# Four cross-attention layers on one core: where ScalarE evicts the transposed finished rows in the second attention layer's loop

## The chip, the cores and the metric

One core of a Trainium2 chip runs the kernel. The metric is the device time of one execution in microseconds. A measurement of this kernel can tell about 0.2% (0.8 us) from no change.

## What is computed

Four cross-attention layers follow one another on x (16 x 64 x 256) with one context of the same shape. The code below numbers them 0 to 3, and the change is in layer 2, in the part that the code runs as its second loop of eight-slot trips. What matters of the reference is that layer:

```python
h = jnp.concatenate([x, latents], axis=1)
q = (latents @ q_w + q_b).reshape(b, k_len, NH, DH)
kv = (h @ kv_w + kv_b).reshape(b, p + k_len, NH, DH, 2)
attn = jnp.einsum('bkhd,bnhd->bhkn', q, kmat) / DH      # 16 heads of 16
attn = softmax(where(full_mask, attn, -inf))
attn_out = (attn @ v) @ out_w + out_b + residual
out = rmsnorm(attn_out, postnorm_w)                     # the finished rows
out = gelu(out @ mlp_w1 + mlp_b1) @ mlp_w2 + mlp_b2
return out + residual
```

Behind it comes layer 3, attention with 32 query heads and 8 key heads, and a layer norm.

## The kernel before

The 1024 tokens are eight tiles of 128. A **trip** of layer 2 works on two tiles (u = 0 and 1), and there are four trips: trip 0 is written out, trips 1 and 2 are one loop body, trip 3 is written out. All five engines run their own program of the same trips, each trip being eight **slots** (k = 0 to 7), and they meet at semaphores only. The order of the work on an engine is the order of the lines in its function `slot(i, k)`, written by hand; the engine takes its instructions in that order. Slots 0 to 3 and 4 to 7 do the same for the two tiles, so a trip is two **halves**.

On TensorE (the `slot` from L1237), a half is this row of work, with the line of its instructions: scores (L1179), `turn` (L1188, which transposes 128 x 512 exponentials), `out_project` (L1220) of the tile that was attended in the half before, values (L1205), turn, `project_keys` (L1141), scores, turn, `project_queries` and `stream` (L1154, L1167), values, turn, `project_values` (L1161), and `turn_y` (L1231), which transposes the finished, normalised rows of a tile into bank 7 of PSUM. `turn_y(i, 0)` stands in slot 7, the last thing of trip i, and `turn_y(i - 1, 1)` in slot 3.

On ScalarE (the `slot` from L1507), each slot has an exponential pass `exps(i, k + 3)` (L1489) and an eviction of transposed P `keep_turned(i, k + 2)` (L1495). Slots 0 and 4 have besides `keep_values` (L1478) and `keep_y` (L1504). `keep_y` waits for `turn_y`, evicts its two 128 x 128 blocks from bank 7 into yT, scaled, and signals `yT_kept`. In slots 2 and 6 there is `squares` (L1499), from which GpSimd (L1033, L1035) and VectorE (L1681) make the normalised rows that `turn_y` takes.

`out_project` writes into the same bank 7. That is why it waits for the eviction of the tile before:

```python
pe.wait_ge(att_made[u], i + 1)
if u or not is_first(i):
    pe.wait_ge(yT_kept[1 - u], i + u)
```

So in slot 0 of trips 1, 2 and 3, and in slot 4 of trips 1, 2 and 3, `out_project` needs a `keep_y` of the same slot; in slot 4 of trip 0 it needs none. VectorE's part in a half is two maxima (L1651), four subtractions (L1660), the softmax's reciprocal and product (L1667, L1669), the residual (L1676), the normalised rows (L1681) and a blend of keys (L1645). GpSimd masks keys (L1007) and adds biases (L1028, L1029).

The multi-layer perceptron of layer 2 (L1301, L1316) runs after all trips, and layer 3 (L1350 and on) behind it.

Of the kernel before, what the change touches and what calls it, by code (L numbers as in the profile page):

```python
# [68 lines left out]
def is_first(i):  # L69
    return isinstance(i, int) and i == 0  # L70


def is_last(i):
    return isinstance(i, int) and i == TRIPS - 1
# [22 lines left out]
def build(nc, a, out):  # L97
    ctx = ExitStack()
    with ctx:
# [862 lines left out]
        with nc.Block() as block:  # L962
# [490 lines left out]
            def _(act):  # L1453
                act.wait_ge(zero2, 3)

                def keep_keys(i, u):
                    act.wait_ge(k2_made[u], i + 1)
                    if not is_first(i):
                        act.wait_ge(kz_made[u], KT * i)
                    for m in range(KT):  # L1460
                        last = nc.scalar.activation(keys2[:, u, m, :, :, :].rearrange("p b e s -> p (b e s)"),
                                                    b_kv2[:, m * H:(m + 1) * H], ACT.Identity, bias=l2_kb[:, m:m + 1])
                    last.then_inc(k2_kept[u], 1)

                def keep_queries(i, u):
                    act.wait_ge(x2tok_made[u], i + 1)
                    if not is_first(i):
                        act.wait_ge(s2_made[KT * u + KT - 1], i)
                    for m in range(KT):
                        last = nc.scalar.activation(q2[:, u, m, :, :].rearrange("p b s -> p (b s)"), b_q2[:, m * P:(m + 1) * P],  # L1470
                                                    ACT.Identity, bias=l2_qb[:, m:m + 1], scale=1.0 / L2_D)
                    last.then_inc(q2_kept[u], 1)

                def keep_values(i, u):
                    act.wait_ge(v2_made[u], i + 1)
                    act.wait_ge(ones2_made[u], i + 1)
                    for b in range(BT):
                        last = nc.scalar.mul(v2[:, u, b, :, 0:4:3, :],  # L1478
                                             b_kv2[:, b * H:(b + 1) * H].rearrange("p (h o d) -> p h o d", o=2, d=L2_D),
                                             ones2[:, u, b, 0, 0:1])  # L1480
                    last.then_inc(v2_kept[u], 1)

                def keep_stream(i, u):
                    act.wait_ge(x2tok_made[u], i + 1)
                    nc.scalar.copy(x_tok[:, SLOTS * i + u, :], b_x2).then_inc(x2tok_kept[u], 1)

                def exps(i, k):
                    act.wait_ge(s2_less[k % UT], reached(i, k))
                    nc.scalar.activation(sc[:, k, :, :], sc[:, k, :, :], ACT.Exp).then_inc(p2_made[k % UT], 1)  # L1489

                def keep_turned(i, k):
                    act.wait_ge(p2T_made[k % UT], reached(i, k))
                    if not is_first(i):
                        act.wait_ge(o2_made[k // UT], i)
                    nc.scalar.copy(pT[:, k, :, :], b_p2T.rearrange("p (r n) -> p r n", r=QUARTERS)).then_inc(p2T_kept[k % UT], 1)  # L1495

                def squares(i, u):
                    act.wait_ge(res_made[u], i + 1)
                    nc.scalar.activation(sq[:, u, :], res[:, u, :], ACT.Square, accum_out=ssq[:, u:u + 1]).then_inc(ssq_made[u], 1)  # L1499

                def keep_y(i, u):
                    act.wait_ge(yT_made[u], i + 1)
                    for k in range(KT):
                        last = nc.scalar.mul(yT[:, k, bass.ds((SLOTS * i + u) * P, P)], b_end2[:, k * P:(k + 1) * P],  # L1504
                                             l2_pw[:, k:k + 1])
                    last.then_inc(yT_kept[u], 1)
                def slot(i, k):  # L1507
                    after = not is_last(i)
                    if k + 3 < UNITS:
                        exps(i, k + 3)  # L1510
                    elif after:
                        exps(i + 1, k + 3 - UNITS)
                    if k + 2 < UNITS:
                        keep_turned(i, k + 2)
                    elif after:
                        keep_turned(i + 1, k + 2 - UNITS)
                    if k == 0:
                        keep_values(i, 1)
                    if k == 0 and not is_first(i):
                        keep_y(i - 1, 0)  # L1520
                    if k == 2 and not is_first(i):
                        squares(i - 1, 1)
                    if after and k == 2:
                        keep_keys(i + 1, 0)
                    if after and k == 3:
                        keep_queries(i + 1, 0)
                        keep_stream(i + 1, 0)
                    if after and k == 4:
                        keep_values(i + 1, 0)
                    if k == 4 and not is_first(i):  # L1530
                        keep_y(i - 1, 1)
                    if k == 6:
                        squares(i, 0)
                    if after and k == 6:
                        keep_keys(i + 1, 1)
                    if after and k == 7:
                        keep_queries(i + 1, 1)
                        keep_stream(i + 1, 1)

                def trip(i):  # L1540
                    if is_first(i):
                        keep_keys(i, 0)
                        keep_queries(i, 0)
                        keep_stream(i, 0)
                        keep_values(i, 0)
                        exps(i, 0)
                        keep_keys(i, 1)
                        exps(i, 1)
                        keep_queries(i, 1)
                        keep_stream(i, 1)  # L1550
                        keep_turned(i, 0)
                        exps(i, 2)
                        keep_turned(i, 1)
                    for k in range(UNITS):
                        slot(i, k)
# [315 lines left out]
```

## Time and profile before

| what | us |
|---|---|
| median of 3 runs (389.35 to 390.15) | 389.55 |
| the profiled execution, its own time | 389.25 |
| its span in the trace | 387.2 |
| TensorE busy | 334.7 (86%) |
| TensorE weight loads busy | 262.0 (68%) |
| VectorE busy | 227.4 (59%) |
| ScalarE busy | 179.0 (46%) |
| GpSimd busy | 110.4 (29%) |

A busy share is an average over stages. Layer 2's trips lie between about 128 and 224 us of the span, its perceptron from there to about 283, layer 3 from there to the end. The 2.05 us between the span and the execution's own time lie around the span. In the trace, a row of the waits says who was waited for and for how long in total; a row of the timeline gives the start, the time and what ended the idle time before it; the chain lists what released what, back from the end. Each of these puts a wait for several semaphores down to the one that came last.

### The profile page before, as it was taken

The page shows a single profiled execution, that of the slowest core. Times are in us where ns is not written, and L with a number is a line of the kernel's source. Part 1 is how long each engine was busy: PE and PEld are TensorE (multiplying, and loading weights), DVE is VectorE, ACT ScalarE, POOL GpSimd, SP SyncE. Part 2 cuts the span into 40 slices and gives each one's busy share as a digit, 9 for nine tenths or more (in the row PEclk, how much of TensorE's full clock was granted, in tenths as well). Part 3 has the DMA queues.
Part 4 walks back from the last instruction along what each step waited for, and adds up shares of the span by engine and source line. Part 5 has one row for each costly group of instructions (what it writes and reads, how often), then busy time and mean ns, then how long its engine had stood idle before and what let it go on. Part 6 is the DMA issues. An engine that isn't in the chain of part 4 may idle for free.

```text
span 387.2 us, 9969 instructions
## 1 busy us (share of the span) xinstructions
PE 334.7 (86%) x3856; PEld 262.0 (68%) x3856; DVE 227.4 (59%) x476; ACT 179.0 (46%) x466; POOL 110.4 (29%) x177
## 2 busy tenths in 40 slices
PE   4889978899959997987897699999999989889861
PEld 3678867799937776765675488888866656555440
DVE  4297886345524667555756440000256899999976
ACT  2455544255515656555655351231556534454430
POOL 3010140000013234414413231000046665576421
PEclk9999998999979999999999899999999999999986
DMA  5901099024401111011000000000000000000000
GB/s 143 330 30 55 27 269 139 0 56 82 111 0 41 45 42 42 14 32 41 0 0 3 2 2 27 2 0 0 29 0 15 17 14 14 31 14 14 15 15 27
DMA packets 25841, 16.84 MB, mean 43 GB/s; under 512 B 16080, under 2 KB 24272, under 8 KB 25808
## 3 DMA queue, kind: packets, MB, share of 16 engines
q1 hardware_dynamic: 25808, 16.38, 15.9%
q8 instruction: 23, 0.38, 0.4%
q14 instruction: 10, 0.08, 0.1%
HBM read 9.03 MB, written 1.05 MB: 26 GB/s over the span
## 4 chain that ended last, share of the span: by engine, by line
PE 43%; DVE 16%; issue 6%; ACT 4%; POOL 1%; DVEq 0%; POOLq 0%; ACTq 0%
PE psum L1316 7%; PE psum L1301 7%; PE psum L1188 4%; PE psum L1141 4%; DVE sc L1734 4%; PE psum L1205 4%; DVE rsum L1744 3%; PE psum L1161 3%; PE psum L1220 2%; PE psum L1179 2%; PE psum L1350 2%; DVE res L1752 2%; PE psum L1154 2%; DVE nmax L1738 2%; DVE res L1764 2%
## 5 line engine op out<-in xcount | busy, mean ns | idle before, releaser
L1099 POOL TENSOR_TENSOR sc<-sc,nmax 128x512 f32<-128x512 f32 x32 | 33.8, 1057 | 76.4 <-DVE nmax L1738 76.4
L1589 ACT ACTIVATE sc<-sc 128x512 f32<-128x512 f32 x32 | 20.2, 630 | 43.5 <-POOL sc L1099 43.3
L1495 ACT COPY pT<-psum 128x512 f32<-128x512 f32 x32 | 18.7, 585 | 39.9 <-PE psum L1188 39.9
L1651 DVE TENSOR_REDUCE nmax<-psum 128x8 f32<-128x1024 f32 x16 | 19.6, 1225 | 29.1 <-PE psum L1179 29.1
L1360 PEld LDWEIGHTS psum<-ident,sc 128*128 128x128 f32 x128 | 14.0, 140 | 30.4 <-ACT sc L1589 26.4
L1350 PE MATMUL psum<-k3z,qz 128*128 128x512 f32 x64 | 33.4, 609 | 0.5
L1799 DVE TENSOR_TENSOR x_tok<-psum,x_tok 128x256 f32<-128x256 f32 (+1 forms) x8 | 3.4, 425 | 45.7 <-PE psum L1316 45.7
L1565 ACT ACTIVATE gT<-psum,columns 128x256 f32<-128x256 f32 x32 | 13.4, 469 | 33.4 <-PE psum L1301 33.4
L1301 PE MATMUL psum<-yT,mlp_w 128*128 128x256 f32 (+1 forms) x128 | 28.6, 379 | 0.0
L1316 PE MATMUL psum<-mlp_w,gT 128*128 128x256 f32 x128 | 28.4, 379 | 0.0
L1360 PE MATMUL psum<-ident,sc 128*128 128x128 f32 x128 | 19.8, 277 | 9.4 <-ACT pT L1595 9.4
L1734 DVE TENSOR_TENSOR sc<-psum,ff_mask 128x512 f32<-128x512 f32 x32 | 21.9, 683 | 9.0 <-PE psum L1350 8.2
L1316 PEld LDWEIGHTS psum<-mlp_w,gT 128*128 128x128 f32 x128 | 24.2, 190 | 3.6 <-issue 0.5
L1301 PEld LDWEIGHTS psum<-yT,mlp_w 128*128 128x128 f32 x128 | 24.2, 190 | 3.2
L1738 DVE TENSOR_REDUCE nmax<-sc 128x8 f32<-128x512 f32 x32 | 22.0, 686 | 1.1
L1007 POOL TENSOR_TENSOR kz<-keys,columns 128x512 f32<-128x512 f32 x16 | 16.3, 1042 | 21.2 <-DVE keys L1645 21.2
L1489 ACT ACTIVATE sc<-sc 128x512 f32<-128x512 f32 x32 | 20.5, 641 | 3.9 <-DVE sc L1660 3.5
L636 ACT ACTIVATE p<-psum,nmax 128x256 f32<-128x256 f32 x32 | 14.8, 469 | 15.0 <-DVE nmax L773 15.0
L428 PE MATMUL psum<-mm,mn 128*128 128x256 f32 x64 | 18.7, 417 | 2.9 <-ACT mm L626 2.8
L1660 DVE TENSOR_TENSOR sc<-psum,nmax 128x512 f32<-128x512 f32 x32 | 20.6, 686 | 0.9
L1188 PE MATMUL psum<-ident,sc 128*128 128x128 f32 x128 | 20.8, 285 | 0.1
L1141 PE MATMUL psum<-ring,squares 128*128 128x256 f32 x64 | 17.1, 415 | 3.1 <-PEq L116 2.7
(166 smaller groups left out, 761.4 us busy)
## 6 DMA issues: line engine op xcount, KB each, us to landing
mlp_w<-in_mlp_w SPq DMA_DIRECT2D x2, 1024.0 KB, 9.3
ring<-hT SPq DMA_DIRECT2D x8, 256.0 KB, 2.4
squares<-in_squares SPq DMA_DIRECT2D x1, 1536.0 KB, 10.8
x_ring<-in_x SPq DMA_DIRECT2D x8, 128.0 KB, 2.2
c_ring<-in_ctx SPq DMA_DIRECT2D x8, 128.0 KB, 2.3
l_weights<-in_l_weights SPq DMA_DIRECT2D x1, 1024.0 KB, 5.4
c_ring<-hT SPq DMA_DIRECT2D x8, 128.0 KB, 2.3
x_ring<-hT SPq DMA_DIRECT2D x8, 128.0 KB, 2.3
```

What stands on the lines that cost most here:

```text
L1099: nc.gpsimd.tensor_tensor(s, s, spread(nmax[:, k % UT, :], 2, S), ALU.add).then_inc(s3_less_max[k % UT], 1)
L1141: last = nc.tensor.matmul(b_kv2[:, m * H:(m + 1) * H], l2_kw[:, k, m * P:(m + 1) * P], ring[:, u, k, :, :, :], start=(k == 0), stop=(k == ...
L1188: last = nc.tensor.transpose(b_p2T[:, r * P:(r + 1) * P], sc[:, k, r, :], ident[:, :])
L1301: last = nc.tensor.matmul(b_up[j][:, f * TOK:(f + 1) * TOK], mlp_w1[:, k, (2 * j + f) * P:(2 * j + f + 1) * P], yT[:, k, bass.ds(i * TOK, ...
L1316: last = nc.tensor.matmul(b_down[u][:, 0:H], gT[:, f, u * P:(u + 1) * P], mlp_w2[:, f, :], start=(f == 0), stop=(f == FT - 1))
L1350: nc.tensor.matmul(b_s3[k % 2][:, :], qz[:, u, m, b, :, :], k3z[:, u, b, :, :], start=True, stop=True)\
L1360: last = nc.tensor.transpose(b_p3T[:, h * P:(h + 1) * P], sc[:, k % UT, h, :], ident[:, :])
L1489: nc.scalar.activation(sc[:, k, :, :], sc[:, k, :, :], ACT.Exp).then_inc(p2_made[k % UT], 1)
L1589: nc.scalar.activation(sc[:, k % UT, :, :], sc[:, k % UT, :, :], ACT.Exp).then_inc(p3_made[k % UT], 1)
L1660: nc.vector.tensor_tensor(sc[:, k, :, :], b_s2[:, :, p * P:(p + 1) * P], spread(nmax[:, h, p:KVH:2], 2, P), ALU.add).then_inc(s2_less[k % ...
L1734: nc.vector.tensor_tensor(s, b_s3[k % 2][:, :].rearrange("p (h n) -> p h n", h=KVH), spread(ff_mask[:, BT * (SLOTS * i + u) + b, :], 1, KV ...
L1738: nc.vector.reduce_max(nmax[:, k % UT, :], s, AX.X, negate=True).then_inc(nmax3_made[k % UT], 1)
```

## The change

In ScalarE's `slot` of layer 2, the two calls of `keep_y` move to the head of the slot, ahead of `exps`, `keep_turned` and `keep_values`. Nothing else is changed.

```diff
                 def slot(i, k):
                     after = not is_last(i)
+                    if k == 0 and not is_first(i):
+                        keep_y(i - 1, 0)
+                    if k == 4 and not is_first(i):
+                        keep_y(i - 1, 1)
                     if k + 3 < UNITS:
                         exps(i, k + 3)
...
                     if k == 0:
                         keep_values(i, 1)
-                    if k == 0 and not is_first(i):
-                        keep_y(i - 1, 0)
...
-                    if k == 4 and not is_first(i):
-                        keep_y(i - 1, 1)
```

ScalarE's instructions at the head of slot 0 in the loop body (trips 1 and 2), as they stood before. `sc` are the scores and their exponentials, `pT` the transposed P, `v` the values, `yT` the transposed finished rows; ISA and REGISTER_ALU are register operations of the engine's sequencer, and those of L1504 compute where in yT a block goes; the first of the two carries the wait for `turn_y`.

```order
 L1489 ACTIVATE sc<-sc 128x512
 L1495 COPY pT<-psum 128x512
 L1475 REGISTER_ALU
 L1478 ACTIVATE v<-psum,ones 128x8x2x16 x2
-L1504 ISA
-L1504 ACTIVATE yT<-psum,columns 128x128
-L1504 ISA
-L1504 ACTIVATE yT<-psum,columns 128x128
 L1488 REGISTER_ALU
 L1489 ACTIVATE sc<-sc 128x512
```

The four rows of L1504 leave the place behind the values. This is where they go at the same head of slot 0, behind `keep_stream` (L1485) of slot 7:

```order
 L1485 COPY x_tok<-psum 128x256
 L64 UNCONDITIONAL_BRANCH
-L64 ISA
+L1504 ISA
+L1504 ACTIVATE yT<-psum,columns 128x128
+L1504 ISA
+L1504 ACTIVATE yT<-psum,columns 128x128
+L1488 ISA
 L1489 ACTIVATE sc<-sc 128x512
```

The register operation with its wait and both evictions stand ahead of the exponential of slot 0 now, and behind them a register operation for the exponential. Slot 4 of the loop body moves in the same way.

In the last trip, which is written out, the L1504 rows have no register operations. This is ScalarE in slots 3 to 5 of that trip before (each pair of L1489 and L1495 is one slot, and slot 4 is the pair ahead of L1504), from the exponential of slot 3 on:

```order
179 L1489 ACTIVATE sc<-sc 128x512
180 L1495 COPY pT<-psum 128x512
181 L1504 ACTIVATE yT<-psum,columns 128x128 x2
182 L1495 COPY pT<-psum 128x512
183 L1499 ACTIVATE sq,ssq<-res 128x256
```

And the same stretch of the changed kernel:

```order
179 L1504 ACTIVATE yT<-psum,columns 128x128 x2
180 L1489 ACTIVATE sc<-sc 128x512
181 L1495 COPY pT<-psum 128x512 x2
182 L1499 ACTIVATE sq,ssq<-res 128x256
183 L1504 ACTIVATE yT<-psum,columns 128x128 x2
```

The exponential and the eviction of slot 4 stand behind the eviction of the finished rows now. On TensorE, VectorE, GpSimd and the DMA queue no instruction moves.

## Rows read from the trace of the kernel before

**Rows 1.** The page's first line: span and instructions.
```profile
span 387.2 us, 9969 instructions
```

**Rows 2.** Waits of TensorE: line, waited for, total us, times, longest.
```profile
PE psum L1220 <- ACT yT L1504: 10.1, 5, 2.0
...
PE psum L1141 <- PEq L116: 2.7, 1, 2.7
PE psum L1231 <- DVE res L1681: 1.7, 2, 1.2
...
PE psum L1220 <- DVE attT L1669: 1.3, 1, 1.3
```

**Rows 3.** The chain over one stall (trip 1, slot 4): start us, us, what.
```profile
163.01 0.24 PE psum L1231 x2
163.24 0.62 PE psum L1179 x16
163.86 0.60 PE psum L1188 x4
...
164.61 0.07 ACTq L1504
...
164.97 0.84 ACT v L1478 x2
165.81 0.52 ACT yT L1504 x2
166.33 0.14 issue
166.47 0.67 PE psum L1220 x2
```

**Rows 4.** Timeline of TensorE, trip 0, second half, and trip 1's first `turn`: start, us.
```profile
138.81 0.66 PE L1188 MATMUL psum<-ident,sc 128*128 128x128 f32 x4
139.30 1.03 PE L1220 MATMUL psum<-squares,attT 128*128 128x256 f32 x4
...
141.29 0.66 PE L1188 MATMUL psum<-ident,sc 128*128 128x128 f32 x4
...
143.61 0.69 PE L1179 MATMUL psum<-kz,q 32*64 32x256 f32 x16
...
149.18 0.40 PE L1231 MATMUL psum<-ident,res 128*128 128x128 f32 x2
...
150.22 0.66 PE L1188 MATMUL psum<-ident,sc 128*128 128x128 f32 x4
```

**Rows 5.** The same timeline, trip 1, first half.
```profile
152.90 1.10 PE L1220 MATMUL psum<-squares,attT 128*128 128x256 f32 x4 [2.02 <-ACT yT L1504]
...
157.28 0.69 PE L1179 MATMUL psum<-kz,q 32*64 32x256 f32 x16
...
162.84 0.40 PE L1231 MATMUL psum<-ident,res 128*128 128x128 f32 x2
```

**Rows 6.** Timeline of ScalarE: trip 1, slot 4, and an eviction in trip 3.
```profile
162.56 0.66 ACT L1489 ACTIVATE sc<-sc 128x512 f32<-128x512 f32 x1
164.48 0.58 ACT L1495 COPY pT<-psum 128x512 f32<-128x512 f32 x1 [1.26 <-PE psum L1188]
...
215.92 0.63 ACT L1504 ACTIVATE yT<-psum,columns 128x128 f32<-128x128 f32 x2
```

**Rows 7.** Busy time of stretches: TensorE, weights, VectorE, ScalarE, GpSimd (x instructions); granted clock; DMA.
```profile
138.20:149.60 11.40, 11.38 (x210) 8.83 (x209) 8.12 (x13) 7.49 (x18) 4.42 (x9) 1.00 0.14 37
149.60:163.20 13.60, 11.58 (x212) 8.86 (x213) 8.09 (x13) 7.60 (x19) 4.77 (x11) 1.00 0.11 30
...
214.80:221.00 6.20, 4.91 (x78) 3.50 (x76) 2.18 (x3) 1.11 (x3) 0.16 (x1) 0.72 0.00 0
```

**Rows 8.** Timeline of the last trip, slot 4.
```profile
216.17 0.42 DVE L1669 TENSOR_TENSOR attT<-psum,rsum 128x256 f32<-128x256 f32 x1
...
216.69 1.89 PE L1220 MATMUL psum<-squares,attT 128*128 128x256 f32 x4 [1.29 <-DVE attT L1669]
```

## The prediction, made before the changed kernel ran

> **What bounds the kernel now.** I read the page first, then the waits of TensorE, then the chain over one stall, and last the timeline of TensorE beside that of ScalarE. The page gives the span [rows 1]; the 2.05 us between it and the execution's own 389.25 us stay as they are. Of all that TensorE waits for in the whole program, the costliest entry is `out_project` (L1220) on the eviction of the finished rows by ScalarE (L1504): 10.1 us in five waits, none over 2.02 us [rows 2]. The reader should see in the chain how such a wait comes about [rows 3]. `turn_y` ends at about 163.25 on TensorE. The eviction that it feeds starts at about 165.7 (it ends at 166.33 and takes 0.63) [rows 3, 6], because three things are queued ahead of it on ScalarE: the exponential, done by 163.22; the eviction of transposed P, which has to wait for a `turn` that ends at 164.46; and two evictions of values, 0.84 us. TensorE has nothing between the end of that `turn` and the signal, and stands still until 166.47. So the rows were ready to be evicted more than 2 us before they were, and ScalarE was idle for 1.26 us of that time [rows 6]. The chain runs through TensorE, ScalarE and back, which says that this wait is on the path.
>
> How large the whole price is can be read without a model, since the kernel has one half-trip with no such wait: the second half of trip 0, where `out_project` needs no eviction. From the start of `turn` in its first slot to the start of the next scores it takes 143.61 - 138.81 = 4.80 us [rows 4]. The same row of work in trip 1 takes 157.28 - 150.22 = 7.06 us [rows 4, 5]. The difference is **2.26 us**: 2.02 of idle and some 0.2 because the matmuls just behind the idle lose the overlap of their weight loads (`out_project` 1.10 us in place of 1.03). From those scores to `turn_y` the two halves are alike, 149.18 - 143.61 = 5.57 and 162.84 - 157.28 = 5.56 us, so nothing else differs. The free half also holds nearly the same load: 13 VectorE instructions in both, 18 against 19 on ScalarE, 9 against 11 on GpSimd, and TensorE busy 11.38 of 11.40 us [rows 7]. That is the strongest evidence here: a half without the stall runs at TensorE's own pace, and VectorE (8.1 us), ScalarE (7.6 us) and GpSimd (4.8 us) fit under it.
>
> **The change, part by part.** *The eviction moves to the head of slots 0 and 4.* It happens six times; five of the moved pairs are those waited for now, in slot 0 and 4 of trips 1 and 2 and slot 0 of trip 3. New time line for the one of [rows 3]: ScalarE comes to the wait at about 162.6, where it begins the exponential today [rows 6]; `turn_y` ends at about 163.25; and a ScalarE that stands waiting for TensorE starts 0.02 to 0.03 us later (a `turn` ends at 163.86 + 0.60 = 164.46, its eviction starts at 164.48) [rows 3, 6]. The two evictions take 0.63 us and the signal 0.14 [rows 3, 6]: 163.28 + 0.63 + 0.14 = 164.05. The `turn` ahead of `out_project` holds TensorE until 164.46, so 0.4 us are left over. I take the wait as gone: 5 x 2.26 = **11.3 us**.
>
> *The register operation.* In the loop body the wait sits on a register operation, ahead of the eviction. Before, it ran long ahead of its eviction, at 164.61 for one at 165.7, while ScalarE had other work [rows 3]. Now it runs only after `turn_y` has signalled. Its cost is between 0 and what separates the release of ScalarE at 164.48 from the instruction that follows the register operations at 164.97, 0.49 us [rows 3, 6]. The low end leaves the 0.4 us of slack; the high end makes `out_project` 0.1 us late, more if the weight load, which should begin some 0.1 us ahead of the matmul, has to wait too. I take 0.05 us for each of the four halves in the loop, **0.2 us**, nearer to the low end as the operation itself is 0.07 us.
>
> The Trainium skill (Perfetto Trace Analysis, Per-engine timelines) describes an instruction that only the sequencer handles as one where the sequencer waits for the semaphore itself and is free for the next instruction afterwards, while a ScalarE instruction waits in a queue with the sequencer already past it. By that rule nothing behind `keep_y` is prepared during the wait. The trace agrees so far that the L1504 register operation runs in ScalarE's sequencer, 0.07 us at 164.61 [rows 3]; with the rule the term is above zero, and without it the sum would be 11.3 us in place of 11.1.
>
> *What is moved back.* The exponential of slot 0 or 4 used to run at 162.56, under `project_values`. It now starts after the evictions, at about 163.85, and ends near 164.5. Its reader is the `turn` of the next slot. In the free half that begins 141.29 - 138.81, about 2.5 us after the first `turn` (`out_project` and the values stand between), here at 163.86 + 2.5 = 166.3 [rows 3, 4]; so 1.7 us are left and the cost is nothing. If that cover were gone, up to 1.3 us a half would be lost. The eviction of transposed P comes when its `turn` has ended, 164.48, as before, for the exponential is just done; at worst it is 0.1 us late, and its reader is that same later `turn`. The values evictions follow at 164.97 as before; their reader is `project_keys`, behind that `turn`. All DMAs, and the orders of VectorE and GpSimd, stay.
>
> *What is late next.* With the stall gone the half is TensorE's work, end to end. `out_project` also waits for the normalised attention, which the same wait covered up to now; the free half has it in time, with the same VectorE load.
>
> *Slot 4 of the last trip.* Here `out_project` waits for VectorE, not for the eviction: VectorE's product ends at 216.59 and TensorE starts at 216.69 [rows 8]. The eviction ends at 216.55 [rows 6], so moving it gains nothing while the product holds; the exponential and P behind it are read by a `turn` that stands behind `out_project` (1.89 us) and the values. No cost, no gain. The waits of 1.2 and 1.3 us there move earlier as a block [rows 2].
>
> **The sum.** 389.25 - 11.3 + 0.2 = 378.15 us against the profiled execution. The median stands 0.3 us above that execution, so I forecast **378.5 us**, 2.8% less. Everything after the trips starts 11.1 us earlier and depends on nothing with a fixed time: the DMA share is near zero by then.
>
> **The rivals.** *The signal comes a little late.* The slack of 0.4 us is small. If the register work costs its high end of 0.49 us in the loop, and the weight load waits with the matmul, some 0.35 us are lost in each of four halves: 1.4 us, **379.9 us**. For it speaks that nothing in the trace shows a register operation released by a semaphore; against it that the operation is 0.07 us.
>
> *The clock falls elsewhere.* In the last trip the granted clock is at its lower level, 1.2 in place of 2.4 GHz, for part of 214.8 to 221.0 (0.72 in the mean), after a stretch in which TensorE mostly waited [rows 7]. `out_project` takes 1.89 us there and 1.03 at the full clock [rows 4, 8], which is 0.86 us lost. The values behind it are nearly as long at the full clock (141.29 - 139.30 = 1.99 us for both) [rows 4], so I estimate the same loss for them, 1.7 us together. Which of the pauses near the end of layer 2 and in layer 3's last trip meets the lower level may come out otherwise when they lie 11 us earlier: this stretch may vanish, **376.8 us**, or another may join, **380.2 us**. The halves of the loop themselves show 1.00 with and without the stall, so nothing is won there. The Trainium skill (TensorE: Matmul & The Clock Gate, What's actually happening) has the reduced clock as the default that activity releases; by it, less idle can only help, and the sum would be lower or equal. The trace agrees at 1.00 throughout the loop.
>
> *Slower.* ScalarE takes its instructions in order, so a late head holds everything: if what follows the release at the head of slots 0 and 4 took not 0.03 us but as long as the longest wait for a sequencer in the trace, 2.7 us [rows 2], the eviction would be signalled at 163.25 + 2.7 + 0.78 = 166.73, 0.26 us later than today. Five times that is 1.3 us, **390.9 us**. It decides from 2.4 us of delay on. Against it: those 2.7 us occur once in the whole program, and the releases of the other ScalarE instructions take 0.03 us.
>
> *Nothing.* The gain would be eaten if the perceptron waited for something not moved. Its weights landed long before, and I see no such thing.
>
> **How the numbers follow.** My forecast gets 0.62, the late signal 0.17, the clock 0.08 for less and 0.08 for more, no change 0.02, slower 0.03. The range goes from the clock's low case to past its high case and the late signal, 376.6 to 380.9 us. That leaves out about 0.1 to 0.15. Faster by over 0.2% (0.8 us, about what a measurement of this kernel can tell from no change): 0.95; within: 0.02; slower: 0.03.
>
> **What would show it right or wrong.** Right: the entry of `out_project` on L1504 leaves TensorE's waits or falls below 1 us in all; the halves of trips 1 and 2 come to about 11.35 us each (a little more where the loop jumps back); the `turn` to scores distance is 4.80 us; ScalarE waits for `turn_y` at the head of slots 0 and 4, and for `turn` at `keep_turned` no longer than today. Wrong: a wait of `turn` on the exponential (the cover was not there), of `out_project` on VectorE's product (late next), of scores on GpSimd's keys, or a second stretch at the lower clock.

## The result, and the profile after

| | kernel before | changed kernel |
|---|---|---|
| median, us | 389.8 (389.35 to 390.15, 4 runs) | 376.9 (375.59 to 379.35, 4 runs) |
| ratio, 95% interval | | 0.9677 (0.9623 to 0.9731) |
| the profiled execution | 389.25 | 375.59 |
| its span | 387.2 | 373.5 |

The changed kernel is 3.2% faster, 12.9 us by the medians. The forecast was 378.5 us, 2.8%, in a range of 376.6 to 380.9. Run again with twelve more executions in two sittings, it gave 377.71 and 377.77 us, so the forecast is 0.7 to 1.6 us too high. The interval reaches 0.54% to each side, 2.1 us, so a median of this kernel does not tell 0.8 us from no change.

The page's first line and the waits of TensorE (line, waited for, total us, times, longest) answer to [rows 1] and [rows 2]:

```profile
span 373.5 us, 9971 instructions
```
```profile
PE psum L1360 <- ACT pT L1595: 9.4, 19, 2.1
...
PE psum L1141 <- PEq L116: 2.7, 1, 2.7
PE psum L1231 <- DVE res L1681: 1.7, 2, 1.2
...
PE psum L1220 <- DVE attT L1669: 1.2, 1, 1.2
```

The entry of `out_project` (L1220) on the finished rows (L1504), 10.1 us in five waits, is gone, and no other entry of layer 2's trips has grown. The chain over the place that answers to [rows 3], here trip 1, slot 0 (start us, us, what):

```profile
147.23 0.24 PE psum L1231 x2
147.47 0.02 issue
147.49 0.69 PE psum L1179 x16
148.18 0.59 PE psum L1188 x4
148.77 0.87 PE psum L1220 x4
149.64 1.03 PE psum L1205 x64
```

ScalarE no longer stands in the chain. TensorE goes from `turn` straight into `out_project`. The two engines side by side, from the timeline of all engines (start us, us, instructions):

```profile
147.07 0.40 PE L1231 MATMUL psum<-ident,res 128*128 128x128 f32 x2
...
147.62 0.62 ACT L1504 ACTIVATE yT<-psum,columns 128x128 f32 x2 [0.70 <-PE psum L1231]
...
148.11 0.66 PE L1188 MATMUL psum<-ident,sc 128*128 128x128 f32 x4
148.13 0.63 ACT L1489 ACTIVATE sc<-sc 128x512 f32<-128x512 f32 x1
...
148.61 1.03 PE L1220 MATMUL psum<-squares,attT 128*128 128x256 f32 x4
148.81 0.59 ACT L1495 COPY pT<-psum 128x512 f32<-128x512 f32 x1
...
152.91 0.69 PE L1179 MATMUL psum<-kz,q 32*64 32x256 f32 x16
```

From `turn` to the scores it is 152.91 - 148.11 = 4.80 us now, against 7.06 before [rows 4, 5]. ScalarE has the idle time instead, 0.70 us ahead of the eviction, where it costs nothing. The stretches that answer to [rows 7] (us, TensorE, weights, VectorE, ScalarE, GpSimd, granted clock, DMA):

```profile
147.50:158.80 11.30, 11.30 (x208) 8.80 (x208) 7.94 (x13) 7.84 (x19) 4.74 (x11) 1.00 0.13 36
158.80:170.50 11.70, 11.40 (x209) 8.83 (x209) 8.02 (x13) 7.94 (x20) 4.75 (x11) 1.00 0.14 37
```

A half is 11.3 us, all of it TensorE busy. The second has 0.4 us more; at its end the loop jumps back, and the scores behind the jump wait 0.30 us for GpSimd's masked keys (L1007). They do so in both kernels, at 177.12 before and at 170.50 after, so the change did not bring that wait.

**Where the time went.** I measure the trips between two matmuls that both kernels have: the `out_project` of trip 0 and the `turn_y` of the last trip's slot 3. Before, that is 214.52 - 139.30 = 75.22 us; after, 201.15 - 137.19 = 63.96 us. The five halves gave back **11.26 us**. The other 2.4 us of 13.66 between the two profiled executions lie outside: 2.11 us were already won at trip 0 (139.30 against 137.19), ahead of anything that the change touches. Before first, then after (same columns):

```profile
60.00:62.00 2.00, 2.00 (x9) 1.62 (x8) 0.71 (x2) 0.78 (x2) 0.00 (x0) 0.50 1.39 152
62.00:64.00 2.00, 2.00 (x12) 1.95 (x11) 1.04 (x4) 1.55 (x6) 0.00 (x0) 0.69 1.37 181
```
```profile
60.00:62.00 2.00, 1.75 (x15) 1.58 (x14) 1.40 (x5) 1.85 (x6) 0.00 (x0) 1.00 1.40 170
62.00:64.00 2.00, 2.00 (x18) 1.79 (x16) 1.27 (x4) 0.96 (x6) 0.00 (x0) 1.00 1.26 233
```

In layer 0 TensorE had just waited 3.42 us for VectorE in the one trace and 2.98 in the other, and only the first went down to the lower clock level, 1.2 GHz. That is chance of the execution, not the change: the changed kernel's own two later traces went down there too (0.57 and 0.50 in the mean of 60 to 62), and its first `out_project` stands at 137.19, 139.39 and 140.37 us in its three traces. What such differences come to in a whole execution is seen in the kernel before: 389.0 to 389.9 us at a mean granted clock of 0.969, 392.4 to 392.5 at 0.959 to 0.960.

### The profile page after: what moved, and what is told of

Read it like the earlier page. It is cut to its first block, busy times and chain, and to the rows that moved or that the text cites. A ratio compares the mean times of both kernels' runs of the same rounds, so it can differ in the third digit from the quotient of the medians.

```text
span 373.5 us, 9971 instructions
## 1 busy us (share of the span) xinstructions
PE 331.1 (89%) x3856; PEld 259.8 (70%) x3856; DVE 226.5 (61%) x476; ACT 180.1 (48%) x466; POOL 110.8 (30%) x177
## 4 chain that ended last, share of the span: by engine, by line
PE 44%; DVE 16%; issue 5%; ACT 2%; POOL 1%; DVEq 0%; POOLq 0%; ACTq 0%
PE psum L1301 7%; PE psum L1316 7%; PE psum L1188 5%; PE psum L1141 4%; DVE sc L1734 4%; PE psum L1205 4%; DVE rsum L1744 3%; PE psum L1161 3%; PE psum L1179 2%; PE psum L1350 2%; PE psum L1220 2%; DVE res L1752 2%; PE psum L1154 2%; DVE nmax L1738 2%; DVE res L1764 2%
## 5 line engine op out<-in xcount | busy, mean ns | idle before, releaser
L1495 ACT COPY pT<-psum 128x512 f32<-128x512 f32 x32 | 18.7, 585 | 22.2 <-PE psum L1188 22.1
L1489 ACT ACTIVATE sc<-sc 128x512 f32<-128x512 f32 x32 | 20.2, 632 | 4.9 <-DVE sc L1660 4.4
L1007 POOL TENSOR_TENSOR kz<-keys,columns 128x512 f32<-128x512 f32 x16 | 16.4, 1043 | 20.7 <-DVE keys L1645 20.7
L1141 PE MATMUL psum<-ring,squares 128*128 128x256 f32 x64 | 17.1, 416 | 3.1 <-PEq L116 2.7
```

Of the source, the lines that this page charges most:

```text
L1141: last = nc.tensor.matmul(b_kv2[:, m * H:(m + 1) * H], l2_kw[:, k, m * P:(m + 1) * P], ring[:, u, k, :, :, :], start=(k == 0), stop=(k == ...
```

## The experiments

The stretch in the third column is the one above, from trip 0's `out_project` to the last `turn_y` in a slot 3, from each kernel's own trace.

| kernel | median us (runs) | stretch us | waits on the finished rows |
|---|---|---|---|
| before | 389.41 to 390.12 (11 to 15) | 75.22 | 5 x 2.0 |
| changed, again | 377.71 (6) | 63.95 | none |
| changed, again beside the last three | 377.77 (6) | 63.94 | none |
| slot 0 alone | 383.35 (4) | 71.60 | 2 x 2.0 |
| slot 0 alone, pauses filled | 383.67 (4) | 68.66 | 2 x 0.7 |
| slot 4 alone | 388.37 (8) | 72.35 | 3 x 2.0 |
| evictions behind the exponential | 379.01 (4) | 63.95 | none |
| evictions behind transposed P | 386.53 (9) | 71.60 | 5 x 1.3 |
| changed, signal delayed | 379.22 (4) | 64.77 | none |
| changed, exponential late | 380.45 (4) | 64.76 | none |
| TensorE's order changed instead | 380.45 (4) | | 1 x 0.4 |
| changed, two pauses of trip 3 filled | 377.99 (4) | 64.11 | none |
| changed, more pauses filled | 375.23 (6) | 64.17 | none |

**1. The changed kernel again.** No edit.

> The changed kernel once more, nothing edited. Theory A (the change is worth 5 stalls of 2.26 us, and what the first measurement showed beyond that is where short stretches at TensorE's lower clock level fell): the median lies 11 to 12 us below the kernel before, near 378, its runs spread over some us, and the trace shows the distance from turn to scores at 4.80 us in all five halves whatever the total is. Theory B (the change wins something else besides, outside the five stalls): the median stays near 377, 12.9 us below, and the trace shows the same stretch of the program shorter each time.

377.71 us, ratio 0.9703 (0.9663 to 0.9743), 11.8 us below the kernel before in the same sitting. The stretch is 203.34 - 139.39 = 63.95 us, 0.01 from the first trace. Theory A holds: the trips repeat to 10 ns, and what is above or below 11.3 us moves from run to run. The executions went from 376.97 us at clock 0.970 to 381.15 at 0.955. At equal clock, 0.970, the two kernels stand at 377.0 to 377.9 and 388.2 to 389.8 us.

> The changed kernel once more, beside the three above on the same chip. Theory A: 377 to 378 us, 11 to 12.5 us below the kernel before; from the first out_project to turn_y of the last trip 63.95 us.

377.77 us, ratio 0.969 (0.9649 to 0.973), stretch 204.31 - 140.37 = 63.94 us: the same once more. What lies outside the stretch, the time of the profiled execution less the stretch, is 311.6, 313.6 and 314.8 us in the three traces of the changed kernel and 314.0 in the one before. So one and the same program moves by 3.1 us there, more than the 2.4 us that were won outside the stretch in the first pair of traces.

**2. Each slot by itself.** Only the call for k == 0, or only that for k == 4, at the head:

```diff
 def slot(i, k):
     after = not is_last(i)
     if k == 0 and not is_first(i):
         keep_y(i - 1, 0)
-    if k == 4 and not is_first(i):
-        keep_y(i - 1, 1)
...
     if after and k == 4:
         keep_values(i + 1, 0)
+    if k == 4 and not is_first(i):
+        keep_y(i - 1, 1)
```

> Only slot 0's keep_y moves to the head; slot 4's stays behind the values. Three of the five stalls lie in slot 0 (trips 1, 2, 3). Theory A: 3 x 2.26 = 6.8 us below the kernel before, near 382.8; the trace shows two waits of out_project on L1504 of 2.0 us each, both in slot 4. Rival (the halves are coupled, so a half that was won is lost in the next): less than 5 us, with the remaining waits longer than 2.0 us.

> Only slot 4's keep_y moves to the head; slot 0's stays. Two of the five stalls lie in slot 4 (trips 1, 2), and the third move, in the last trip, stands behind VectorE's product. Theory A: 2 x 2.26 = 4.5 us below the kernel before, near 385.1; three waits of 2.0 us remain in slot 0. Rival (moving the eviction of the last trip's slot 4 matters too): another 0.3 to 0.8 us either way, seen between that trip's turn_y and its out_project.

Slot 0 alone came out at 383.35 us, 6.2 below, near the 382.8 of theory A. The waits are as expected, two of 2.02 us, so no half that was won is lost in the next. But the stretch of the one trace (an execution of 384.25 us) is 71.60 us where 75.22 - 6.78 = 68.4 was due, 3.6 us won and not 6.8; that the median came near the forecast is in part luck. The timeline of TensorE shows where the 3.1 us went: the work just behind each of the two stalls is slow.

```profile
162.27 1.18 PE L1220 MATMUL psum<-squares,attT 128*128 128x256 f32 x4 [2.02 <-ACT yT L1504]
163.38 1.08 PE L1205 MATMUL psum<-pT,v 128*32 128x64 f32 x32
164.24 1.08 PE L1205 MATMUL psum<-pT,ones 128*32 128x64 f32 x32
165.25 1.12 PE L1188 MATMUL psum<-ident,sc 128*128 128x128 f32 x4
166.16 2.10 PE L1141 MATMUL psum<-ring,squares 128*128 128x256 f32 x8
```

The values take 1.08 us each in place of 0.65 and `turn` 1.12 in place of 0.66. The same two halves in windows (columns as above):

```profile
162.30:173.80 11.50, 11.50 (x187) 9.33 (x188) 4.92 (x9) 5.08 (x13) 2.30 (x4) 0.85 0.01 4
189.10:200.60 11.50, 11.50 (x186) 9.27 (x187) 5.25 (x9) 5.08 (x13) 2.22 (x4) 0.85 0.00 0
```

From `out_project` to `turn_y` such a half takes 11.49 us (173.76 - 162.27), against 9.94 in the kernel before (162.84 - 152.90), where the clock stood at 1.00 behind all five stalls. So a stall that costs 2.26 us at the higher level can cost 3.8. Each kernel has one trace here, so it stays open whether that differs between kernels or from one execution to the next.

Slot 4 alone missed its forecast: 388.37 us, only 1.1 below its kernel before (0.9954, 0.9923 to 0.9985), where 4.5 were due. In the stretch 2.87 us are won, 75.22 - 72.35. One of its three stalls met the lower clock level as above (180.23 to 191.78 = 11.55 us for a half), which is 1.6 of the missing; the rest is outside the trips. The first `out_project` starts at 141.34, 2.04 us later than before, though the change acts only behind it. Slot 4's kernel first, the one before second:

```profile
58.00:66.00 8.00, 6.61 (x25) 5.66 (x26) 3.98 (x11) 2.32 (x7) 0.88 (x2) 0.57 1.06 167
109.00:121.00 12.00, 8.31 (x28) 7.04 (x29) 2.06 (x7) 1.97 (x7) 2.52 (x8) 0.57 0.00 1
```
```profile
58.00:66.00 8.00, 6.55 (x37) 6.00 (x37) 5.31 (x13) 3.13 (x10) 0.93 (x2) 0.79 1.15 172
109.00:121.00 12.00, 8.86 (x47) 7.07 (x48) 1.93 (x6) 2.58 (x8) 3.17 (x8) 0.72 0.00 1
```

All eight executions of this kernel had mean clocks of 0.954 to 0.964, against 0.969 for most of the kernel before. Why a kernel with the same program up to there goes down to the lower level more often is open. The rival, that the last trip's slot 4 counts, fell: from `turn_y` to `out_project` it is 2.12 us (215.81 - 213.69), 2.17 before and 2.13 in the changed kernel.

**3. How far ahead it must go.** Behind the exponential, or behind both it and transposed P:

```diff
-    if k == 0 and not is_first(i):
-        keep_y(i - 1, 0)
-    if k == 4 and not is_first(i):
-        keep_y(i - 1, 1)
     if k + 3 < UNITS:
         exps(i, k + 3)
     elif after:
         exps(i + 1, k + 3 - UNITS)
+    if k == 0 and not is_first(i):
+        keep_y(i - 1, 0)
+    if k == 4 and not is_first(i):
+        keep_y(i - 1, 1)
```

> Both evictions move, but only to behind the exponential: ahead of transposed P and values. Theory A (what has to be passed is the eviction of P, which waits for a turn, and the values): the exponential is done before turn_y ends, so the eviction starts as early as in the changed kernel and the time is the same within 0.5 us, 11.3 us below before. Rival (the head matters, since the exponential in between delays the eviction): up to 0.6 us a half, 3 us in all, and waits of out_project on L1504 come back with 0.1 to 0.5 us each.

The stretch is 63.95 us, equal to the changed kernel's. The exponential is out of the way before `turn_y` ends, and the eviction waits for TensorE in either order (timeline of all engines):

```profile
151.06 0.66 ACT L1489 ACTIVATE sc<-sc 128x512 f32<-128x512 f32 x1
...
151.34 0.40 PE L1231 MATMUL psum<-ident,res 128*128 128x128 f32 x2
...
151.89 0.63 ACT L1504 ACTIVATE yT<-psum,columns 128x128 f32 x2 [0.17 <-PE psum L1231]
```

The median is 379.01 us, 1.3 above the changed kernel's beside it, so "the same within 0.5 us" missed; half of its executions had clocks of 0.956 to 0.961, and the runs of the two overlap (377.75 to 380.19, and 376.97 to 381.15). By the stretch, passing the exponential is worth nothing.

> Both evictions stand behind transposed P and ahead of the values, so they pass the values alone. Theory A (each instruction that is passed gives its own time): the two evictions start 0.49 us after the eviction of P in place of 1.21 us, so every stall shrinks by about 0.7 us, to 1.3 us; five waits on L1504 of 1.3 us, 6.5 us in all, and from turn to scores 6.3 us; from the first out_project to turn_y in the last trip 75.2 - 3.6 = 71.6 us if the clock stays at its higher level, 1.6 us more for each stall that it falls in; median 385 to 387. Rival (the wait for turn is what matters and the values cost nothing): stalls still at 2.0 us.

386.53 us and a stretch of 71.60 us: the numbers of theory A (five waits of 1.3, 6.5 in all, 71.6). Of a stall of 2.0 us the values account for 0.7, and transposed P, with its wait for `turn`, for 1.3. In the stretch that is 75.22 - 71.60 = 3.6 and 71.60 - 63.95 = 7.65 us. No half behind these shorter pauses is longer in this trace, so none met the lower level.

```profile
PE psum L1220 <- ACT yT L1504: 6.5, 5, 1.3
```

**4. The slack of the signal.** Two copies between the wait and the eviction:

```diff
 def keep_y(i, u):
     act.wait_ge(yT_made[u], i + 1)
+    for e in range(2):
+        nc.scalar.copy(spare[:, 2 * u + e, :], ident[:, :])
```

> The changed kernel with two copies of 128x128 that serve nothing, between the wait for turn_y and the two evictions, some 0.45 us more. It measures how much slack the signal has. Theory A (0.15 us in the loop by the changed kernel's trace, 0.25 in the last trip): out_project starts 0.3 us later than in the changed kernel, the distance from turn to scores goes from 4.80 to 5.1 to 5.3 us in five halves, 2 us in all, median near 379.7. Rival (the slack is the 0.4 us of the prediction): under 0.1 us a half, 0.5 us in all, median near 378.

The copies hold the eviction back by 0.41 us (0.3 net, for they start where the register operation used to be waited for). From `turn` to the scores it takes 154.76 - 149.82 = 4.94 us in the first half and 5.03 in two of the others; the one that begins behind the loop's jump stays at 4.80, and the one in the last trip, which has less work there, takes 3.28 in place of 3.07. That is 0.14 to 0.23 us in four halves, 0.8 us in all (64.77 us), between theory A's 2 us and the rival's 0.5; both forecasts of the total missed. TensorE's line of the first half:

```profile
149.82 0.66 PE L1189 MATMUL psum<-ident,sc 128*128 128x128 f32 x4
150.38 1.10 PE L1221 MATMUL psum<-squares,attT 128*128 128x256 f32 x4
...
154.76 0.69 PE L1180 MATMUL psum<-kz,q 32*64 32x256 f32 x16
```

`out_project` starts 0.56 us after `turn` here and 0.50 in the changed kernel, and takes 1.10 us. Here its start is the end of the eviction and 0.14 us for the signal, 149.62 + 0.62 + 0.14 = 150.38. By the same sum the signal is there at 147.62 + 0.62 + 0.14 = 148.38 in the changed kernel, whose `out_project` starts at 148.61: a slack of 0.23 us. In the next half it is 0.14 us (159.93 - 159.79), in the last trip 0.26 (194.28 - 194.02). That is theory A's slack (0.15 and 0.25), and about half of the predicted 0.4. What theory A had too large is the price of being late.

**5. The cover of the exponential.** In slots 0 and 4 it goes behind transposed P and the values, in all trips:

```diff
-    if k + 3 < UNITS:
+    if k not in (0, 4) and k + 3 < UNITS:
         exps(i, k + 3)
-    elif after:
+    elif k not in (0, 4) and after:
         exps(i + 1, k + 3 - UNITS)
...
+    if k in (0, 4):
+        exps(i, k + 3)
```

> The changed kernel with the exponential of slots 0 and 4 behind transposed P and the values in all trips, so that it ends about 3.2 us after the start of scores. Theory A (its only reader is the turn of the next slot, which starts 3.11 us after the start of scores): that turn waits 0.1 to 0.3 us, and since the exponential of the next slot stands right behind, nothing else moves; 8 halves, 1 to 2.5 us in all, median 379 to 380. Rival (the exponential is not covered by out_project and the values but gates more, for instance the eviction of P behind it): over 0.6 us a half, 5 us or more in all.

The next `turn` starts 2.59 us after the first (152.84 - 150.25) in place of 2.49: 0.1 us a half, 0.81 us over the stretch. The first half of trip 0, which has no `out_project`, loses 0.9 us, the only wait on the exponential in the trace:

```profile
PE psum L1188 <- ACT sc L1489: 0.9, 1, 0.9
```

Together 1.7 us, within theory A's 1 to 2.5; the median of 380.45 is 2.7 above the changed kernel's and just misses its 379 to 380. The clock in the last trip accounts for part of the difference (`out_project` 2.07 us there, 1.13 in the two repeated traces of the changed kernel). `out_project` and the values do cover the exponential, and 1.9 us of delay costs 0.1.

**6. The other engine's order instead.** ScalarE as before, and on TensorE:

```diff
-    if k == 0 and not is_first(i):
-        out_project(i - 1, 1)
     if after and k == 1:
         project_keys(i + 1, 0)
+    if k == 1 and not is_first(i):
+        out_project(i - 1, 1)
```

and the same for slots 4 and 5.

> ScalarE as in the kernel before; on TensorE out_project moves from slots 0 and 4 to behind the key projection of slots 1 and 5, some 3.4 us later. Theory A (the stall was nothing but one engine's order against the other's, so it can be taken away from either side): no wait on L1504 in the loop, the half takes 11.35 us as in the changed kernel, and the median is the same as the changed kernel's within 1 us. Rival (the residual, the squares and the normalised rows that hang on out_project come 3.4 us later and become the new wait, of turn_y on L1681 or of project_queries on the residual): 1 to 2 us a half, and a median of 383 to 388.

Four of the five waits on the finished rows are gone and the fifth, in the last trip, is 0.4 us. A half of the loop is 11.44 us, from scores at 152.00 to scores at 163.44, 0.12 more than the changed kernel's 11.32 (147.49 to 158.81). From the second scores of trip 0 to the last trip's `turn_y` it takes 206.64 - 140.47 = 66.17 us, against 201.15 - 136.08 = 65.07. The stall can be taken away from either side, as theory A has it, and the rival's 1 to 2 us a half did not come. The median, 380.45 us, is 2.7 above the changed kernel's, so "within 1 us" missed: 1.1 us of that is in the trips. Its clocks were 0.955 to 0.968.

**7. Do matmuls in the pause keep the clock level up?** To the kernel with slot 0 alone I added matmuls whose result nobody reads, in the pauses left in slot 4:

```diff
+    if k == 4 and after and not is_first(i):
+        pe.wait_ge(att_made[0], i + 1)
+        for j in range(12):
+            nc.tensor.transpose(b_o2[:, (j % 2) * P:(j % 2 + 1) * P], ident[:, :], ident[:, :])
     if k == 4:
         out_project(i, 0)
```

> The kernel with slot 0's keep_y alone at the head, and 12 transposes that serve nothing put into the two pauses of TensorE that are left in slot 4 of trips 1 and 2. In the kernel without them both halves with a pause ran a while at the lower clock level and took 11.5 us from out_project to turn_y in place of 9.9. Theory C (the pause itself brought the lower level): with the pauses filled both halves take 9.9 us again, the stretch from the first out_project to turn_y of the last trip goes from 71.6 to 68.5 us, the granted clock is 1.00 through the loop, and out_project loses no weight-load overlap, so even 68.2. Rival (the level fell for some other reason, such as the phase of the run): the halves stay at 11.5 us.

The timeline of TensorE over the first of these pauses:

```profile
161.47 1.47 PE L1264 MATMUL psum<-ident 128*128 128x128 f32 x12
163.66 1.10 PE L1220 MATMUL psum<-squares,attT 128*128 128x256 f32 x4 [0.71 <-ACT yT L1508]
164.69 0.65 PE L1205 MATMUL psum<-pT,v 128*32 128x64 f32 x32
165.16 0.63 PE L1205 MATMUL psum<-pT,ones 128*32 128x64 f32 x32
...
173.61 0.40 PE L1231 MATMUL psum<-ident,res 128*128 128x128 f32 x2
```

Both halves are back at 9.95 us (173.61 - 163.66) and 9.94, and the stretch at 68.66 us, with `out_project` itself no earlier. That agrees with theory C but does not show it: one trace stands against one, and in the kernel before five such pauses without any filling had left the level at 1.00 as well. The median did not follow either: 383.67 us against 383.35 without the filling, in another sitting, and the mean clocks are alike (0.953 to 0.969 filled, 0.964 to 0.969 without). Whether the level fell in the unfilled kernel because of the pause, or by the chance of that execution, stays open.

**8. Filling the pauses of the changed kernel.** The same transposes, 6 ahead of the last trip's `turn_y` (slot 3) and 6 ahead of its `out_project` (slot 4); and in a second kernel 16 more at the end of layer 1 and 17 ahead of the last `out_project` of layer 3:

```diff
+    if k == 3 and is_last(i):
+        fill(6)
     if k == 3 and not is_first(i):
         turn_y(i - 1, 1)
...
+    if k == 4 and is_last(i):
+        fill(6)
     if k == 4:
         out_project(i, 0)
```

> The changed kernel with 6 transposes that serve nothing in each of the two pauses of TensorE in the last trip of layer 2, ahead of turn_y and ahead of out_project (1.2 us each). Theory C: the lower clock level, met there in most traces, is not met, the distance from that out_project to the next turn_y is near 5.1 us in place of 6.6, and the median is 0.5 to 1.7 us below the changed kernel's. Rival (TensorE's pauses before these two, or the level's own lag, decide): 6.6 us stays, and the median is the same or up to 0.3 us worse.

> As the one before, and also 9 and 7 transposes in TensorE's pauses at the end of layer 1, ahead of the barrier, and 17 ahead of the last out_project of layer 3. Theory C: the first matmuls of layer 2 (3.75 us for eight at the lower level) and that last out_project (2.08 us for four) run at the higher level or nearer to it, another 1 to 4 us; median 373 to 376. Rival (the barrier's own idle time of 1.6 us and more brings the level down all the same): no gain ahead of layer 2, 1 us at the end, median near 376.

The first tells nothing: 377.99 us, like the changed kernel's 377.77. From `out_project` to the next `turn_y` it has 5.12 us (210.64 - 205.52), as theory C said, but the two repeated traces of the changed kernel have 5.11 and 5.12 too, without any filling; its first trace had 6.63. So one program meets the lower level at that place in one execution and not in another.

The second is the best version: **375.23 us** (373.08 to 375.5, six runs), ratio 0.9599 (0.9562 to 0.9636), 2.5 us below the changed kernel beside it, at mean clocks of 0.980 to 0.990 in place of 0.961 to 0.971; its slowest run is faster than the fastest of the changed kernel beside it (377.31). At the start of layer 2 the eight matmuls of L1141 take 2.50 us; they take 3.75 in each of the thirteen other traces, the kernel before included. The last `out_project` of layer 3 takes 1.13 in place of 2.08, but the kernel of experiment 4 has 1.13 there too, without filling. The windows at the start of layer 2, changed kernel first:

```profile
108.00:112.00 4.00, 1.33 (x4) 1.09 (x4) 1.10 (x3) 0.00 (x0) 1.13 (x6) 0.56 0.00 0
```
```profile
108.00:112.00 4.00, 1.74 (x13) 1.34 (x13) 1.10 (x3) 0.27 (x1) 0.06 (x1) 1.00 0.00 0
```

TensorE still waits 1.91 us behind the barrier, and the level still falls, only later (0.65 in the mean of 112 to 116). So less is won than the 1.25 us of those eight: from the last matmuls ahead of the barrier (L565) to the first `out_project` it takes 29.25 us, against 29.81, 30.59 and 30.49 in the three traces of the changed kernel, 0.6 to 1.3 us. How the 2.5 us of the medians divide among the places that were filled was not measured one by one.

## Why the prediction was right, and where it was not

**The bound and the price** held. The stall was the wait of `out_project` on an eviction that stood behind other work; the price read from the half without it, 2.26 us, is what each of the five halves gave. In the last trip it is 5.33 us from `turn` to scores before (210.24 - 204.91) and 3.07 after (196.86 - 193.79), 2.26 again. The sum of 11.3 us stands against 11.26 measured. Only the split of the 2.26 was off: of the 0.24 us beside the idle time 0.07 is the longer `out_project`, and 0.16 is that without the wait it starts before the end of `turn` (148.61 against 148.11 + 0.66 = 148.77).

**The register operation** was over-priced. It delays the eviction, as was said: 0.15 us from the end of `turn_y` to its start in the loop (147.47 to 147.62), 0.03 in the last trip, where there is none (193.22 to 193.25). But nothing of that reached TensorE, so the term of 0.2 us measured 0. By the Trainium skill (Perfetto Trace Analysis, Per-engine timelines) an instruction that only the sequencer handles waits for its semaphore in the sequencer, which fetches the next one only afterwards. The 0.12 us between the two agree with that in direction.

**The slack of the signal** was read too large, 0.4 us in place of 0.14 to 0.26 (experiment 4): the step took the end of `turn` as the time by which the signal must be there, while `out_project` begins 0.16 us ahead of that end (and its first weight load at 148.50, another 0.11 earlier). The rival of the late signal was therefore nearer than its working says. It did not come true here.

**What is moved back** cost nothing, as predicted, and experiment 5 shows the cover: 1.9 us of delay costs 0.1 us. The "up to 1.3 us" for a missing cover was met in no half of the changed kernel; the one half without that cover, in experiment 5, lost 0.9.

**What is late next.** Nothing was; VectorE's product never held `out_project` in the loop. **Slot 4 of the last trip** neither gained nor lost: 2.17 us before, 2.13 after.

**The range's miss in the middle.** The forecast was 1.6 us above the first median and 0.7 to 0.8 above the repeated ones. Of that 0.2 is the register term. The rest I put down to the clock, the rival that I had placed at layer 2's end and in layer 3's last trip only. In fact the levels differ from run to run in layer 0 too, as the windows of the two traces show, and behind the barrier of layer 2, where the way from L565 to the first `out_project` takes 29.81 to 30.59 us in three traces of one program. And I said that in the loop nothing is won on the clock. That is true of the profile before, which stands at 1.00 behind all five stalls; experiment 2 has traces where the halves behind such stalls are 1.55 to 1.62 us longer, so it is not true of such stalls in general. How much of the medians' difference came that way was not measured. The prediction also concluded, from the reduced clock being the default, that less idle can only help. In single places it did not: the last `out_project` of layer 3 took 1.28 us before and 2.08, 1.99 and 2.08 in the three traces of the changed kernel.

**The rivals.** The late signal (379.9) fell: no wait on L1504 is left. The slower case (390.9) fell with it: the release takes 0.15 us, and the case needed at least 2.4. The clock's low case of 376.8 names nearly the first median, but not for its reason: the stretch at the lower level in the last trip was still there in that trace (`out_project` 1.35 us, the half's work 6.63), and the one in layer 0 was missing. In the two repeated traces it did vanish, as that case has it, and its price was 6.63 - 5.12 = 1.5 us against the 1.7 that I had estimated; the medians were still 377.7 and 377.8, because the lower level was met elsewhere, in layer 0 for one.

## What to carry to other kernels

When an engine waits for a short eviction, look at what stands ahead of that eviction in the other engine's order, above all at an instruction that itself waits for the engine that is standing still; moving the eviction past that one instruction brought most of the gain here (7.65 of 11.26 us in the stretch), and it need not go to the very head. If the program has one iteration without the wait, its length prices the stall better than the idle time does (2.26 us against 2.02). And where a matmul engine has pauses left, compare a change by a stretch between two instructions of its trace as well as by the median: the stretch of the changed kernel repeated to 0.02 us where its medians moved by 0.9 us. One trace of a stretch can still meet the lower level, as in experiment 2, so look at the granted clock in it.

## What the runs showed of the hardware

Each of these kernels has one trace. Behind the same pause of 2.0 us the granted clock stayed at 1.00 five times out of five in the kernel before; the lower level followed it two times out of two in the kernel with slot 0 alone and one time out of three with slot 4 alone, at 1.55 to 1.62 us each. With matmuls without a reader in the pause it stayed at 1.00 both times. Eight matmuls of 128 x 256 at the start of layer 2 took 3.75 us in all thirteen traces without filling there, and 2.50 in the one with the pauses ahead of them filled. A register operation that carries a wait, ahead of an eviction, put the eviction's start at 0.15 us behind the end of what it waits for, against 0.03 without it.
